# The first gather of token rows no longer waits for the constants

**Profiler page.** One profiled execution on the slowest core, in us unless ns is written; L12 is line 12 of the kernel. 1 busy time (PEld: TensorE's weight loads), 2 busy tenths in 40 slices (PEclk: granted clock), 3 DMA queues, 4 the chain that ended last, 5 costly groups with the idle time before them and its releaser, 6 DMA issues.

```text
span 1558.7 us, 26835 instructions
## 1 busy us (share of the span) xinstructions
PE 1362.7 (87%) x8530; PEld 628.9 (40%) x8592; DVE 1143.4 (73%) x2380; ACT 768.2 (49%) x1191; POOL 658.4 (42%) x1245
## 2 busy tenths in 40 slices
PE   0365787999999999999999999999999999999978
PEld 0133353534444443534344444435353444433322
DVE  2336567888887889797888888888878887857444
ACT  0332435465463737464654647373646555363432
POOL 4457283626444463636263544535362524320000
PEclk9756778999999999999999999999999999999989
DMA  4002020302020020302020201103030201020000
GB/s 120 7 8 53 2 53 2 53 9 51 5 53 7 23 38 8 52 8 52 8 51 2 53 6 30 30 8 52 8 52 8 47 9 47 3 53 9 0 8 8
DMA packets 39910, 42.61 MB, mean 27 GB/s; under 512 B 23040, under 2 KB 33664, under 8 KB 38272
## 3 DMA queue, kind: packets, MB, share of 16 engines
q1 hardware_dynamic: 35760, 37.71, 10.5%
q0 software_dynamic: 4096, 4.20, 3.5%
HBM read 27.87 MB, written 14.02 MB: 27 GB/s over the span
## 4 chain that ended last, share of the span: by engine, by line
PE 50%; DVE 21%; issue 17%; POOL 6%; ACT 4%; DMA 1%; SPq 1%; DVEq 1%; POOLq 0%; ACTq 0%
PE psum L429 46%; DVE hh L1167 4%; PE psum L435 3%; DVE nm L1042 2%; DVE ek L944 2%; DVE xg L1160 1%; ACT pr L791 1%; POOL ek L1216 1%; DVE st L884 1%; DVE uT L935 1%; POOL y L1261 1%; DVE mt L998 1%; DVE mt L1007 1%; POOL mt L359 1%; POOL mt L361 1%
## 5 line engine op out<-in xcount | busy, mean ns | idle before, releaser
L1167 DVE TENSOR_TENSOR hh<-psum,sl 128x1024 f32<-128x1024 f32 x192 | 234.7, 1222 | 142.6 <-PE psum L429 74.8
L827 ACT ACTIVATE sl<-psum 128x1024 f32<-128x1024 f32 x192 | 195.7, 1020 | 257.0 <-PE psum L429 248.1
L1042 DVE TENSOR_REDUCE nm<-psum 128x1 f32<-128x384 f32 (+3 forms) x384 | 213.4, 596 | 64.9 <-PE psum L429 64.0
L429 PE MATMUL psum<-xh,w 64*128 64x512 f32 x768 | 223.9, 660 | 29.8 <-DVE x L1068 26.5
L429 PE MATMUL psum<-xg,w 64*64 64x512 f32 (+1 forms) x1024 | 210.9, 636 | 8.1 <-DVE hh L1167 7.7
L429 PE MATMUL psum<-maskb,identb 128*128 128x128 bf16 x1024 | 200.5, 223 | 7.5 <-ACT pr L791 2.5
L791 ACT ACTIVATE pr<-psum 128x512 f32<-128x512 f32 (+1 forms) x352 | 172.6, 564 | 64.0 <-PE psum L429 62.8
L429 PE MATMUL psum<-hh,w 128*64 128x512 f32 x768 | 197.2, 606 | 2.9 <-DVE hh L1167 2.9
L1208 POOL DMA_INDIRECT x<-in_table,idxc x128 | 122.9, 960 | 40.5 <-issue 35.3
L429 PE MATMUL psum<-ks,qs 128*128 128x128 bf16 (+3 forms) x480 | 120.5, 307 | 10.7 <-DVE nm L1042 7.3
L429 PE MATMUL psum<-qs,ks 128*128 128x256 bf16 (+3 forms) x482 | 114.7, 303 | 9.8 <-ACT pr L791 2.6
(11 more groups left out here) (224 smaller groups left out, 2354.4 us busy)
## 6 DMA issues: line engine op xcount, KB each, us to landing
qs<-qscr SPq DMA_DIRECT2D x32, 256.0 KB
qscr<-qp SPq DMA_DIRECT2D x16, 384.0 KB, 2.5
qs<-qscr SPq DMA_DIRECT2D x32, 128.0 KB
out<-ot SPq DMA_DIRECT2D x32, 128.0 KB, 2.0
kscr<-kp SPq DMA_DIRECT2D x16, 192.0 KB, 2.7
ks<-kscr SPq DMA_DIRECT2D x16, 192.0 KB
x<-in_table,idxc POOLq DMA_INDIRECT x128, 3.3
ks<-kscr SPq DMA_DIRECT2D x16, 128.0 KB
```

The source lines that it names most:

```text
L429: return pe.matmul(out, lhsT, rhs, start=start, stop=stop, **k)
L827: act.activation(sl[:, u % 2, :, :], h1pair, ACT.Silu).then_inc(s["silu"], 1)
L1042: dve.tensor_reduce(out=nm[:, t, b * NH + h:b * NH + h + m], in_=sring[u % 2][:, 0:m * w].rearrange("p (h w) -> p h w", w=w), axis=AX, op= ...
L1167: tt(out=hh[:, k % 2, :, :], in0=h3pair, in1=sl[:, k % 2, :, :], op=ALU.mult).then_inc(s["hh"], 1)
```

**Old kernel.**

| what | value |
|---|---|
| time, median of 3 runs | 1560.05 us (1550.34 to 1563.08) |
| profiled execution, its own time | 1560.51 us |
| its span in the trace | 1558.7 us |
| busy: TensorE, VectorE, ScalarE, GpSimd | 1362.7, 1143.4, 768.2, 658.4 us |
| mean granted clock of TensorE | 0.944 of full speed |
| queue of the gathers (q0) | 4096 packets, 4.20 MB, 3.5% of 16 engines' span |
| queue of all other transfers (q1) | 35760 packets, 37.71 MB, 10.5% |

**Reference program.**

```python
h = ple_table[:, 192:256][input_ids]                 # the gather
h = h + _L0_attn_ref(_layernorm(h), Wq, ..., norm_scale)   # recurrence; out / rms * norm_scale
h = h + _L0_ffn_ref(_layernorm(h), ln1_w, ..., w3)   # attention, then 8 experts, top 2
```

**Change tried.** GpSimd's wait for the constants is taken out of its set-up and put ahead of its first step that reads a constant, `m14` of the first pair. The multiplication into `pad` ahead of the gathers read the constant `nscale`; it now reads the preset `half3`.

```diff
             pool.wait_ge(cleared, presets)
-            pool.wait_ge(loaded, 16 * LOADS)
             pool.wait_ge(rows, ROW_STEPS)
...
-                        tt(out=pad[:, 0:1], in0=nscale[:, 0:1], in1=nscale[:, 0:1], op=ALU.mult)
+                        tt(out=pad[:, 0:1], in0=half3[:, 0:1], in1=half3[:, 0:1], op=ALU.mult)
                         for g in range(G):
                             pool.indirect_dma_start(
...
                     if step == "m14":
+                        if not later(n):
+                            pool.wait_ge(loaded, 16 * LOADS)
                         pool.wait_ge(s["hf"], upto("hf", n))
```

**After the run.** Run time stayed within half a per cent, down by 0.46%.

The kernel after the change takes 1544.22 us (median of 20 runs, 1537.60 to 1552.87); the kernel before, run beside it, takes 1549.93 us (20 runs, 1544.94 to 1563.08). The ratio is 0.9954 with a 95% interval of 0.9933 to 0.9974. In microseconds that is a gain of 7.1 (1549.93 x 0.0046), and 4.0 to 10.4 by the interval. The ratio is estimated from all the executions and is not the quotient of the two medians, which lie 5.7 us apart.

The account below looks back on a forecast made before the run. The prediction took only a wait, GpSimd's for the last constant, to bound the start. Moving copy and gathers 10.2 us ahead, less contention, gains 8 to 10, say 9.5 us: 1560.05 - 9.5 gives about 1550.5 us, range 1541 to 1558.

Parts of the forecast that it names:

- The early issue: At the kernel's start, index copy and eight gathers move ahead by 10.2 us, the last gather issued at 20.6 us.
- What contention would take from it: At the start, gathers beside constants delay these to 24.3 us; VectorE's casts hold the reduction to about 26, not 24.2 us.
- the gathers' own landing: Between gather issue and first reduction: a landing, 3.0 to 4.4 us, may stretch too; no size given for the stretch.
- The estimate of 3.4 us: Transfer engines at the start: eight gathers cost about 3.4 us, from the page's 3.5% of 16 engines' span for 128.
- That the start reaches the end: Behind the start: one dependent chain, no load waiting for its own clock time, so the 9.5 us gain reaches the end.
- The absolute time: Whole kernel after the change: about 1550.5 us, range 1541 to 1558; within 1% of before given 0.87.
- the base: Whole kernel before the change: 1560.05 us, from which the prediction subtracted the gain of 9.5 us.
- The way to slower: TensorE's clock, 0.68 early: shifted phases may put low grants on denser matmuls, about 1565 us; slower by over 1% 0.03.

**Why the prediction was right, and where it was off.**

The main cause of the gain: GpSimd no longer waits for the last constant (it did until 20.9 us) before it issues the first eight gathers, so VectorE's first reduction of the gathered rows starts at 27.16 us instead of 34.44 us, and all that follows moves with it. With that wait put back alone the gain was gone (ratio to the kernel before 1.0017, 0.9984 to 1.0050), and with the first gather held back by memsets, so that the reduction came 27.0 us later than before the change, the time rose by 28.2 us (18.4 to 37.9).

**The early issue, foretold as 10.2 us: right.** The index copy moved from 20.91 to 10.73 us, the last gather from 30.78 to 20.52 us.

**What contention would take from it: mis-sized.** The prediction reckoned with 0 to 2 us, 9.5 us of gain as the likeliest, because the eight gathers hold all 16 transfer engines for an estimated 3.4 us, and it looked for the loss mainly in the constants, which would land later and hold up VectorE's casts. Measured were 2.9 us of loss (10.2 less 7.3), and by the other path, the gathers' own landing, which the prediction named but gave no price of its own. The last constant did land 2.3 us later (its cast starts at 23.19 instead of 20.88 us), but the casts were done at 24.77 us and VectorE waited a further 2.4 us for the gathers. The gathers had gone from 3.3 us to 6.6 us between issue and landing: their first packet started 4.4 us after the first gather (at 15.97 and 11.56 us) and not 1.9 us (at 23.7 and 21.83 us), and the records of their 256 packets add up to 6.1 us of all 16 engines among the constants' packets and 3.6 us without them. The estimate of 3.4 us was right for quiet engines and was used for busy ones. With the 2.0 MB of expert weights (4.41 less 2.44 MB) loaded after the first gather instead, the reduction started at 24.21 us, 3.0 us earlier, and the kernel took 1539.78 us beside 1548.87 us before the change. So it was the constants' transfers beside the gathers that cost it, and not a first use of the queue: the kernel before had that too, and its first eight gathers landed in 3.2 to 3.9 us. Whether the packets wait in the transfer engines or at the memory behind them is not separated.

The Trainium skill, page "DMA: Bandwidth & Descriptors", section "Queues, rings and completion order", says that a transfer engine takes turns between the queues that have work for it, one packet at a time. The trace agrees in part: the second to fourth gathers were issued behind the last constant (13.02 to 15.53 us, the constant at 12.30 us) and landed ahead of it (by 22.3 us, at 6.5 to 6.8 us each, the constant at 23.1 us), so one queue did not stand behind the other. But the gathers' first packet came 4.4 us after the first gather, 2.5 us later than on quiet engines, while a record of the constants averages 0.12 us there (91.1% of 5 us x 16 engines / 597 packets, 11 to 16 us). Turns of one such packet do not explain that wait, and its cause stays open.

**That the start reaches the end: right, as far as intervals of 3 to 10 us either way can show it.** The prediction argued that behind the start lies one dependent chain and that everything shifts. The stretch from the first reduction to the last steps of the first pair's recurrent layer (VectorE's line L1023) took 81.3 us before and 81.4 us after, and in all four changed kernels the time moved by the reduction's shift within its interval.

**The absolute time: 1550.5 us foretold, 1544.22 us measured.** The step that failed is the base. It was 1560.05 us, the median of three runs; 20 runs of the same kernel gave 1549.93 us. The base was 10.1 us too high, the gain 2.4 us too large (9.5 against 7.1; 3.8 against the 5.7 us between the medians). The two errors pull opposite ways, and that the forecast ended only 6.3 us off, within its range of 1541 to 1558 us, is in part luck.

**The way to slower, low grants of the clock on denser matmuls: it did not come.** The clock does shift single executions by more than the whole gain. In the two profiles the stretch from the last steps of the first pair's recurrent layer to its attention (from the first L1023 to the first L1068) took 88.5 us at a mean grant of 0.72 before and 83.6 us at 0.76 after. But the same kernel spreads from 1537.60 to 1552.87 us, with grants from 0.956 to 0.944, and over many runs the shift of the start (5.7 to 7.3 us) suffices for the gain of 7.1 us. Whether the change also moved the clock's mean by a few microseconds is within the intervals, and stays open.

**What to carry to other kernels.**

At the head of a kernel, ask of each engine's wait for "all constants" which of them its first instruction reads; here the only one went into an unused tile, and the whole chain stood behind it. A load that is moved forward lands among the transfers that it no longer waits for: take its landing time from a stretch with the transfers that it will then run beside, not from a quiet one (6.6 us against 3.3 us here), and push back what is needed late. And where executions spread by 15 us, a base of three runs can be off by as much as here, 10 us; compare ratios from runs side by side.

**What the runs showed of the hardware.**

A small packet among large transfers starts later, and its record is longer too. The records of the gathers' packets average 222 ns before (7.9% of 45 us x 16 engines / 256), 382 ns among the constants (21.8% of 28 us x 16 / 256), and 198 ns with the expert weights out of the way (12.7% of 25 us x 16 / 256). About half of them are under 512 B (60 of the 122 that run alone from 16 to 21 us with the weights late), so the others are about twice as long. The later start does not go by the DMA share alone: with the weights late, the first packet started 2.1 us after the first gather (at 13.64 and 11.57 us), though SyncE's loads took 92% of the engines from 11 us until then; with the weights among those loads, it started after 4.4 us, at 91%. What decides it is open.

VectorE's casts were slower while GpSimd wrote memsets. With 20 memsets of 128x2048 running, the three casts of constants took 1.95, 1.79 and 1.90 us; in the kernel after, without them, 0.43, 0.23 and 0.29 us. The three small steps behind the casts took 0.15 to 0.16 us both times.

TensorE's granted clock, at one of its two levels at a time (1.2 and 2.4 GHz), averaged 0.67 to 0.76 of the upper one between the first reduction and about 200 us, and differed there between two executions over the same work (0.72 and 0.76); the stretch with the higher grant was 4.9 us shorter, and TensorE was busy for 57.24 us in it instead of 61.19 us. The mean over the whole span, 0.944 to 0.956 in the 20 executions after the change, goes with the time: 1552.87 us at the low end, 1537.60 us at the high one.
